# Half of each batch's softmax exponentials read PSUM directly, one head at a time, with the negative maximum as offset

## What was changed

ScalarE's exponential of heads 0 to 7 reads the scores in PSUM, one instruction per head, with `mx` as its offset; the maximum is stored negated. VectorE's shift handles heads 8 to 15 only and adds. TensorE writes the mask of banks 2 and 3 first, once VectorE's shift is done, and that of banks 0 and 1 after ScalarE's eight exponentials. The maximum of a batch waits until these exponentials of the batch before have read `mx`.

```diff
-                for r in range(NG):
-                    if b > 0 and r % 2 == 0:
-                        pe.wait_ge(shifted, 2 * b - 1 + r // 2)
+                for r in (2, 3, 0, 1):
+                    if b > 0 and r == 2:
+                        pe.wait_ge(shifted, b)
+                    if b > 0 and r == 0:
+                        pe.wait_ge(probs_done, 2 * b - 1)
                     pe.matmul(bank[r][:, :], identb[:, :], causal[:, :, :].rearrange("p g k -> p (g k)"), start=True, stop=False,
                               skip_group_check=True)
...
             def exponent(b, half):
-                act.wait_ge(shifted, 2 * b + half + 1)
-                some = pr[:, half * 8:(half + 1) * 8, :]
-                act.activation(some, some, ACT.Exp).then_inc(probs_done, 1)
+                if half == 0:
+                    act.wait_ge(max_done, b + 1)
+                    if b > 0:
+                        act.wait_ge(p_turned, (b - 1) * NG + 2)
+                    for g in range(8):
+                        last = act.activation(pr[:, g, :], scores[:, g * P:(g + 1) * P], ACT.Exp, bias=mx[:, g:g + 1])
+                    last.then_inc(probs_done, 1)
+                else:
+                    act.wait_ge(shifted, b + 1)
+                    some = pr[:, 8:16, :]
+                    act.activation(some, some, ACT.Exp).then_inc(probs_done, 1)
...
             def largest_scores(b):
 
                 dve.wait_ge(scores_done, b + 1)
-                dve.tensor_reduce(mx[:, :], scores[:, :].rearrange("p (g k) -> p g k", g=NH), AX.X, ALU.max).then_inc(max_done, 1)
-
-            def shift(b, half):
-
-                if half == 0:
-                    dve.wait_ge(max_done, b + 1)
                 if b > 0:
-                    dve.wait_ge(p_turned, (b - 1) * NG + 2 * half + 2)
-                some = slice(half * 8, (half + 1) * 8)
-                dve.tensor_tensor(pr[:, some, :], scores[:, half * 1024:(half + 1) * 1024].rearrange("p (g k) -> p g k", g=8),
-                                  mx[:, some].unsqueeze(2).broadcast_to([P, 8, P]), ALU.subtract).then_inc(shifted, 1)
+                    dve.wait_ge(probs_done, 2 * b - 1)
+                dve.tensor_reduce(mx[:, :], scores[:, :].rearrange("p (g k) -> p g k", g=NH), AX.X, ALU.max,
+                                  negate=True).then_inc(max_done, 1)
+
+            def shift(b):
+
+                dve.wait_ge(max_done, b + 1)
+                if b > 0:
+                    dve.wait_ge(p_turned, b * NG)
+                dve.tensor_tensor(pr[:, 8:16, :], scores[:, 1024:2048].rearrange("p (g k) -> p g k", g=8),
+                                  mx[:, 8:16].unsqueeze(2).broadcast_to([P, 8, P]), ALU.add).then_inc(shifted, 1)
```

More of the change, by code:

```diff
@@ L682, in _ @@
                     if b == NB:
-                        pe.wait_ge(shifted, 2 * NB)
+                        pe.wait_ge(shifted, NB)
                         turn_pair(0, TURNED[0])
@@ L1078, in _ @@
                 largest_scores(b)
-                shift(b, 0)
-                shift(b, 1)
+                shift(b)
                 if b == 0:
```

## The computation

```python
scores = jnp.einsum('bhqd,bhkd->bhqk', q, kj) * SCALE
scores = jnp.where(causal[None, None], -jnp.inf, scores)
new_m = jnp.maximum(m, scores.max(axis=-1, keepdims=True))
exp_c = jnp.exp(scores - new_m)
new_s = s * exp_old + exp_c.sum(axis=-1, keepdims=True)
out = out * (s / new_s) * exp_old + jnp.einsum('bhqk,bhkd->bhqd', exp_c / new_s, vj)
```

## Where the time went without the edit

| | |
|---|---|
| median of three executions | 386.83 us (386.82 to 388.05) |
| profiled execution, its own time | 386.43 us |
| its span in the profile | 384.7 us |
| mean granted TensorE clock | 0.914 of full speed |
| TensorE, VectorE, ScalarE, GpSimd busy | 313.2, 245.2, 113.8, 225.3 us |
| the stretch 24 to 68 us: TensorE, VectorE, ScalarE, GpSimd busy | 39.79, 39.37, 30.46, 26.16 of 44 us |

### Its profile

How to read it: one execution, slowest core, us unless ns; L and a number is a source line. 1 busy time by engine, 2 the same in 40 slices (tenths; PEclk the granted TensorE clock), 3 DMA queues, 4 the chain that set the end, 5 groups by cost and what they waited for, 6 DMA issues and landing times.

```text
span 384.7 us, 6986 instructions
## 1 busy us (share of the span) xinstructions
PE 313.2 (81%) x1879; PEld 224.3 (58%) x1889; DVE 245.2 (64%) x495; ACT 113.8 (30%) x200; POOL 225.3 (59%) x215
## 2 busy tenths in 40 slices
PE   3948998866987898959205789999999999999961
PEld 1435655555633333346202478888888888888851
DVE  1657999885898999996611145455454545545455
ACT  1217767721111000002101134343333434334320
POOL 7896922443051766742177044999998899800753
PEclk9969999996996999989555799999999999999995
DMA  5932599912015212230023103535262635100335
GB/s 177 280 128 70 173 358 350 355 28 109 3 27 218 44 38 45 37 109 2 1 98 120 60 23 97 153 137 202 95 204 96 204 102 184 55 27 28 102 97 185
DMA packets 30355, 46.38 MB, mean 121 GB/s; under 512 B 3488, under 2 KB 24832, under 8 KB 29952
## 3 DMA queue, kind: packets, MB, share of 16 engines
q1 hardware_dynamic: 24176, 23.07, 19.4%
q0 software_dynamic: 6016, 20.98, 16.5%
q10 hardware_dynamic: 144, 2.10, 1.4%
HBM read 33.91 MB, written 12.21 MB: 120 GB/s over the span
## 4 chain that ended last, share of the span: by engine, by line
PE 51%; DVE 22%; issue 10%; POOL 9%; DMA 5%; DVEq 1%; ACT 1%; POOLq 0%; SPq 0%
PE bank L820 24%; PE scores L820 9%; PE scores L826 6%; DVE z L1149 4%; POOL sorted_x L537 4%; DVE HN L1001 3%; PE bank L621 3%; DVE pr L1050 3%; DVE YO L1157 2%; POOL gy L552 2%; POOL rstd L436 1%; PE bank L582 1%; POOL kh L452 1%; DVE X L1069 1%; DVE mx L1041 1%
## 5 line engine op out<-in xcount | busy, mean ns | idle before, releaser
L517 POOL TENSOR_TENSOR kv<-CT 128x512 f32 (+1 forms) x32 | 32.8, 1049 | 19.7 <-PE scores L757 15.3
L820 PE MATMUL bank<-s2h,h1h 128*128 x92 | 38.1, 414 | 1.4 <-issue 1.4
L476 POOL TENSOR_TENSOR s2l<-raw,s2h 128x2048 fp32r<-128x2048 f32 x8 | 36.7, 4589 | 0.7
L820 PE MATMUL bank<-s2h,h1l 128*128 x92 | 36.0, 392 | 0.0
L820 PE MATMUL bank<-s2l,h1h 128*128 x92 | 35.9, 391 | 0.0
L1157 DVE TENSOR_REDUCE YO<-z 128x512 f32 (+1 forms) x32 | 34.0, 1066 | 0.0
L1250 DVE TENSOR_TENSOR xl<-scores,xh 128x256 fp32r<-128x256 f32 x23 | 9.8, 425 | 37.8 <-ACT xh L964 37.8
L436 POOL TENSOR_TENSOR rstd<-ve,minus_half 128x4 f32<-128x4 f32 (+2 forms) x8 | 8.7, 1089 | 39.1 <-DVE ve L991 39.1
L1264 DVE TENSOR_TENSOR a<-bank,B 128x512 f32<-128x512 f32 x23 | 15.9, 692 | 21.7 <-PE bank L820 21.7
L949 ACT ACTIVATE a<-a 128x512 f32<-128x512 f32 x23 | 14.6, 633 | 48.2 <-DVE a L1264 48.2
L960 ACT ACTIVATE a<-a 128x512 f32<-128x512 f32 x23 | 14.6, 633 | 45.8 <-DVE a L1286 45.8
(11 more groups left out here) (182 smaller groups left out, 803.0 us busy)
## 6 DMA issues: line engine op xcount, KB each, us to landing
raw<-in_w POOLq DMA_DIRECT2D x16, 512.0 KB, 4.1
raw<-in_w POOLq DMA_DIRECT2D x8, 1024.0 KB, 5.9
xg<-sorted_x SPq DMA_DIRECT2D x23, 128.0 KB, 2.1
sorted_y<-yt SPq DMA_DIRECT2D x23, 128.0 KB, 1.7
sorted_x<-zeros SPq DMA_DIRECT2D x2, 1024.0 KB, 7.7
sorted_y<-zeros SPq DMA_DIRECT2D x2, 1024.0 KB, 10.4
B<-in_b SPq DMA_DIRECT2D x1, 2048.0 KB, 13.8
us<-kernels SPq DMA_DIRECT2D x16, 128.0 KB, 3.1
```

The source lines that it names most:

```text
L476: pool.tensor_tensor(low[:, e % 2, :, :], raw[:, :, :], high[:, e % 2, :, :].bitcast(F32), ALU.subtract).then_inc(done, 1)
L517: pool.tensor_tensor(o, kk.unsqueeze(3).broadcast_to(shape), kk.unsqueeze(2).broadcast_to(shape), ALU.mult).then_inc(kv_done, 1)
L820: last = pe.matmul(o, a[:, j, :], w[:, bass.ds(e % 2, 1), j, :].rearrange("p o n -> p (o n)"), start=(j == 0 and m == 0), stop=(j == n_k - ...
```

## Expected

TensorE was taken to set the 6.93 us round, which new waits on ScalarE's exponentials lengthen to 7.6 us; about six rounds at 0.7 us more add 4.2 us: 386.8 + 4.2 = 391.0 us, range 388.3 to 395.5 us.

## On the chip

The kernel now needs 2.0% more time.

The changed kernel takes 394.69 us (median of four executions, 393.54 to 396.12), before it was 386.82 us in the same comparison. The ratio is 1.0201, 95% interval 1.0174 to 1.0228: slower by 7.9 us, on the forecast side and inside the forecast range, but nearly twice the forecast 4.2 us.

What follows compares the result with a forecast made beforehand.

Steps and rivals of the forecast that it cites:

- The bound of the round: Steady attention rounds: TensorE and VectorE both full at 6.93 us, so sparing VectorE about 1.2 us alone moves nothing.
- The chain of the new round: Attention round: 4.30 us until the exponentials start, 1.6 for them, 1.7 for masks, gap and scores; 7.6 us in all.
- the length of the eight exponentials: ScalarE, heads 0 to 7: 0.27 us each with overlapping neighbours, 1.4 to 2.2 us together, taken as 1.6 us.
- A smaller miss: ScalarE in each round: the exponentials of heads 0 to 7 start no earlier than before, 4.30 us after the scores ended.
- The last batch: End of the attention: the later exponentials and the subtraction VectorE is spared roughly cancel, so no time is added.
- The way to a faster kernel: Second pair of normalisations, 6.58 us against 0.73, falls clear of its slowdown: 5.8 us back, about 385.2 us; faster 0.06.

## Afterwards

### Why the prediction had the direction right and the size at half

**The main cause, shown by the runs.** The forecast was 391.0 us, 4.2 us more than before; it became 394.69 us, 7.9 more. The change made ScalarE's exponential of eight heads 2.16 us long where it had been 1.05, and made the mask of the next batch wait for its end. The attention's round grew from 6.93 to 7.99 us, and about six rounds lie on the path: the last scores start 6.62 us later. With the eight offsets left out and all waits as in the change, the eight instructions took 1.46 us, the round 7.30, and the kernel 389.63 us against 394.69. With one instruction for all eight heads and one offset, it took 1.11 us, the round 7.14, and the kernel 389.23 us. The wait is needed for this: where the same eight instructions, here 2.43 us, ran in place in SBUF and VectorE freed all banks as before, the round was 7.26 us. That kernel still took 392.57 us, mostly outside the rounds: in its profiled execution the last batch alone took 3.5 us more than before. ScalarE's added work thus costs time without the wait too, but in another place.

**The bound of the round: not tested by itself.** The forecast said that TensorE and VectorE both filled the round, so that taking 1.2 us of subtraction from VectorE would gain nothing there. With a single short exponential and VectorE spared, the round was 7.14 us, no shorter than before, but there the masks wait 0.58 us for VectorE's one subtraction. No kernel spared VectorE and left the masks' waits as they were.

**The chain of the new round: right.** The forecast said that the exponentials start behind four copies, and that two masks and the scores follow them. The trace shows this chain, with 4.08, 2.16 and 1.75 us where 4.30, 1.6 and 1.7 were forecast.

**The step that failed: the length of the eight exponentials.** The forecast took 0.27 us for an exponential of 128 columns, from a row whose instruction has no offset of its own from a tile, let neighbours overlap by 0.11 us, and settled on 1.6 us between 1.4 and 2.2. The measured 2.16 us lies at the upper bound by luck: that bound stood for short instructions without overlap, and what came was longer ones with overlap. Each instruction of the change reads an offset per partition and lasts 0.387 us. From eight of 0.387 us in 2.16 us, the overlap is (8 x 0.387 - 2.16) / 7 = 0.13 us, so the overlap was about right and the single instruction too short by 0.11 us. The one-instruction pair gives the offset alone: 1.108 us with, 1.018 without, 0.09 us. The rest is the neighbours: without offsets, eight in a row lasted 0.308 us each at the median (0.271 to 0.358) and not the 0.27 of the lone one. The Trainium skill, "ScalarE: Activation LUTs", section "What ACT_TABLE_LOAD costs", gives about 93 ns for each pointer operand and an overlap of about 93 ns between neighbours. The runs agree on the first; on the second the eight in SBUF do (0.096 us, from 0.388 us each and 2.43 us in all), while the eight that read PSUM overlap by 0.13.

**A smaller miss that went the other way.** The exponentials were expected to start no earlier than before, 4.30 us after the scores; they start after 4.08. Before, TensorE turned the next query 0.13 us after the scores, behind VectorE's normalisation; with VectorE spared, it goes into the query without a pause, at 57.86 us where the scores end by 57.94. These 0.22 us are what the trace shows of the spared subtraction in a round. The query's row before:

```profile
60.50 0.44 PE L611 MATMUL bank<-ident,xn 128*128 128x128 f32 x2
```

**The last batch: not a draw.** The forecast let the later exponentials and the spared subtraction cancel. In the one profiled execution of each kernel, from the last scores to the last normalisations the changed kernel takes 17.92 us, before 16.97, so 0.95 us more. TensorE waits there 1.64 us for the exponentials, and the next eight transposes take 1.97 us where they took 1.09, at a granted clock of 0.50:

```profile
80.00:82.00 2.00, 1.99 (x10) 1.99 (x11) 0.94 (x8) 1.88 (x3) 0.91 (x1) 0.50 0.00 1
```

With the offsets left out the wait was 0.93 us, the clock stayed at 1.00 through this stretch, and the same path took 16.71 us. That is 0.26 us less than before and fits the spared subtraction: VectorE's first reciprocal behind the subtraction started 5.74 us after the last scores, before 5.98.

**The way to a faster kernel did not come.** The pair of normalisations that takes 6.58 us instead of 0.73 moved with everything else and took 6.57 us: in both kernels GpSimd's split of the weights starts 0.05 us ahead of it (83.07 and 83.12 us, 90.64 and 90.69), however late the attention ends. GpSimd computes the `rstd` that the pair waits for just before that split, so the two stay together. The row before and the row after:

```profile
83.07 1.90 POOL L474 TENSOR_SCALAR s2h<-raw 128x2048 fp32r<-128x2048 f32 x1
```

```profile
90.64 1.89 POOL L474 TENSOR_SCALAR s2h<-raw 128x2048 fp32r<-128x2048 f32 x1
```

That the split is what makes the pair slow was not tried by itself.

**What stays open.** After the attention, the stretch from the last normalisations to the gating took 17.82 us before and 18.69 after, the eight routing products 1.03 us at a granted clock of 1.00 and 1.86 us at 0.50. With the single exponential, the profiled execution showed 18.69 us without an offset and 17.78 with one, although both kernels do the same work there. So this 0.9 us does not follow from the change's work; whether it differs between executions of one kernel no trace shows, as each kernel has one. From the gating to the end it was 283.8 us before and 284.9 after, and 284.3 to 285.7 in the other four kernels, which was not followed up. The pieces 6.62, 0.95, 0.87 and 1.16 us make up the 9.6 us between the two profiled spans. The medians differ by 7.9 us, and the profiled execution of the changed kernel was its longest.

### What to carry to other kernels

Before work moves from one engine to another, write down the chain of the next round with the new waits in it; here 1.2 us of work left an engine and gave back 0.22 us of the round, and what it became landed on the one link that the next scores wait for. Size a split instruction from a row with the same operands, offset included, and with neighbours like its own: eight narrow exponentials with offsets take twice the time of one wide one over the same columns. And where one of two releases of a buffer is dropped, look at what the other engine did in the time between them: here it wrote two masks.

### What was unexpected in the hardware

- An offset per partition cost ScalarE 0.09 us per instruction at 1024 columns (1.108 against 1.018 us) and 0.08 us at 128 (0.387 against 0.308 us, eight in a row).
- Eight exponentials with offsets of the same columns take 2.16 us from PSUM and 2.43 us in place in SBUF: 0.387 and 0.388 us each, with more overlap from PSUM.
- In the last batch TensorE waited for the exponentials 0.93 us with eight without offsets, 1.64 us in the changed kernel, and 1.90 us with eight in place in SBUF. In the first its granted clock stayed at 1.00. In the second it fell to 0.50, 1.2 of 2.4 GHz, during the wait, and was back at 1.00 by 83.0 us. In the third it was still 1.00 when the wait ended, fell 1.3 us later and stayed at 0.50 for some 10 us; that kernel took 3.5 us more from the last scores to the last normalisations than the one before. That the clock followed from the wait was not tried by itself.
